# Attention stage: weighted values in two halves of 256 queries, and a reordered DMA queue

## The chip, the cores and the metric

The kernel runs on one core of a Trainium2 chip. The metric is the device time of one execution in microseconds (us). Five engines work side by side and meet at semaphores: TensorE (PE, its weight loads apart as PEld), VectorE (DVE), ScalarE (ACT), GpSimd (POOL), and SyncE (SP), whose queue issues all DMAs here.

## The reference

The input x is 16 batches of 1024 tokens with 256 channels. It is normalised, and two branches are multiplied and added to it: grouped-query attention with 16 heads of 16 channels in 4 groups, and a gated feed-forward block.

```python
xn = _layernorm(x)
scores = jnp.einsum('bqhd,bkhd->bhqk', q, k) * SCALE      # q, k, v from xn; 4 heads share one k and v
weights = jax.nn.softmax(scores, axis=-1)
out = jnp.einsum('bhqk,bkhd->bqhd', weights, v).reshape(B, T, 256)
s = out @ Wo
g = silu(ffn(xn))                                          # hidden width 768, int weights / 127
return x + s * g
```

## The kernel before

A first stage (some 778 us) computes q, k, v and the gate for all tokens and puts them in device memory. The change doesn't touch it. The second stage, `attend`, does the attention of one batch after another.

**Slots.** A batch has 8 half steps `hs`: 4 groups `g` of 4 heads, each with 2 halves of 512 queries. A half step has 8 key tiles `kt` of 128 keys. One key tile of one half step is a slot `s`; there are 64 in a batch and 1024 in all. In a slot TensorE computes four scores (one head each, 128 keys by 512 queries, line 896) into three rotating PSUM banks, and ScalarE reads each with an exponential into `probs` (line 999), a ring of NR = 4 slots. A score waits until the bank's last use, three uses before, has been read (`s_read`).

**Weighted values.** `weighted_values` (line 907) multiplies `probs` by the values, four float32 matmuls of 128 x 32 weights and 512 columns, one for each head, side by side in four column tiles of the array. They accumulate over the 8 key tiles in bank 3 (`O_BANK`). They come LAG = 2 slots late, behind the second score of a slot. At the first key tile they wait for `o_copied`: ScalarE has copied the sums of the half step before out of that bank (`copy_outputs`, line 973), which it does in slot 1 of a half step (kt = LAG - 1), behind the third exponential.

**Maxima.** The softmax subtracts each query's maximum. It is computed a group ahead: each slot holds two max scores (line 123, each a pair of matmuls, 128 queries by 1024 keys, in a ring of two pairs of banks), and VectorE reduces each (line 152). In a half step's slot 2 (`TURN_KT`) TensorE turns the maxima of a half step (line 916); ScalarE reads them twice, as float32 `max_turned` and as the float16 high part (lines 981 and 982), and GpSimd subtracts for the low part (line 1047). SyncE sends both parts into rows of `q_stack` (`send_max`, line 843), so that the score matmul itself subtracts the maximum. The first score of the next half step waits for them (`max_in`).

**Projection.** The output projection of the batch before is done in 8 slots, s = 5, 8, 11, ... 26 (line 925, behind the slot's fourth score); ScalarE copies its result (line 990) and GpSimd multiplies by the gate and adds x (lines 1061 and 1063).

**SyncE's queue** is in program order. For each group: `load_step` (19 DMAs: q and k parts and v of a group for the batch to come, or at g = 0 group 3 of this batch; lines 101, 103 and 104) behind a wait for the weighted values; then for each half: `send_outputs` (line 812), at the first half step of a batch `gather_outputs` of the batch before (lines 818 and 822, behind a wait for the landing of the outputs), `send_max`, and `spread_inverses` (lines 827 and 831: the inverses of the softmax sums go out, and come back spread over partitions, once `invert_sums`, line 1020 on VectorE, has made them). TensorE's order is this, and the sections below speak of its places:

```python
for j in range(PER_GROUP):
    scores(b, s, j)
    if j % 2 == 0 and has_maxima(b, hs):
        maxima.max_scores(pe, next_g, half, 2 * kt + j // 2, use, use)
    if j == 1:
        late_values(b, s)
if turns_maxima(b, s):
    turn_max(b, s)
if b and s in PROJECT:
    project(b - 1, *PROJECT[s], S_USE[b, s, "project"])
```

Of the kernel before, what the change touches and what calls it, by code (L numbers as in the profile page):

```python
# [27 lines left out]
BANK = 512  # L28
# [672 lines left out]
def attend(nc, psum, ident, maxima, x, w_o, gate_in, outputs, inverses, out, batches):  # L701
# [56 lines left out]
    with ExitStack() as ctx:  # L758
# [23 lines left out]
        max_split = sem("max_split")  # L782
        gated = sem("gated")
# [14 lines left out]
        read0, av0, copied0, stored0, norm0, o_sent0 = S_BANKS, NR, 1, 16, 2, 16  # L798
# [4 lines left out]
        def _(sp):  # L803
# [44 lines left out]
            for b in range(batches):  # L848
                for g in range(GROUPS):
                    if not (b == batches - 1 and g > 0):  # L850

                        sp.wait_ge(av_done, SLOTS * b + HALVES * KT * g + av0)
                        maxima.load_step(sp, b + (g > 0), (g + GROUPS - 1) % GROUPS)
                    for half in range(HALVES):
                        hs = HALVES * g + half
                        if hs:
                            send_outputs(b, hs - 1)
                        elif b:
                            send_outputs(b - 1, HALF_STEPS - 1)
                            gather_outputs(b - 1, 1)  # L860
# [6 lines left out]
                        if hs == 0 and b:  # L867
                            spread_inverses(b - 1, 1)
# [17 lines left out]
        def _(pe):  # L886
# [13 lines left out]
            def weighted_values(b, s):  # L900

                kt, g = s % KT, s // KT // HALVES
                pe.wait_ge(s_read, S_USE[b, s, PER_GROUP - 1] + 1 + read0)
                if kt == 0:
                    pe.wait_ge(o_copied, HALF_STEPS * b + s // KT + copied0)
                for j in range(PER_GROUP):
                    ins = pe.matmul(psum[32 * j:32 * j + 32, O_BANK], maxima.v_ones[:, g, kt],  # L907
                                    probs[:, kt % NR, HEAD_AT[j]], start=(kt == 0), stop=(kt == KT - 1))
# [20 lines left out]
            def late_values(b, s):  # L929

                if s >= LAG:
                    weighted_values(b, s - LAG)
                elif b:
                    weighted_values(b - 1, s - LAG + SLOTS)
# [3 lines left out]
            for b in range(batches):  # L938
                for s in range(SLOTS):
# [7 lines left out]
                    for j in range(PER_GROUP):  # L947
# [4 lines left out]
                        if j == 1:  # L952
                            late_values(b, s)
                    if turns_maxima(b, s):
                        turn_max(b, s)
                    if b and s in PROJECT:
                        project(b - 1, *PROJECT[s], S_USE[b, s, "project"])
            for s in range(SLOTS - LAG, SLOTS):
                weighted_values(batches - 1, s)
# [4 lines left out]
        def _(act):  # L964
# [3 lines left out]
            def copy_outputs(b, hs):  # L968

                g, half = hs // HALVES, hs % HALVES  # L970
                act.wait_ge(av_done, SLOTS * b + KT * (hs + 1) + av0)
# [3 lines left out]
            def read_maxima(b, s):  # L975
# [4 lines left out]
                act.wait_ge(maxima.max_in[half], 2 * MAX_ROWS * 16 * (step // HALVES) + maxima.MAX_IN0)  # L980
                nc.scalar.activation(max_turned[:, half], turned, ACT.Copy, scale=1.0 / maxima.MAX_UNIT)
                nc.scalar.activation(maxima.max_parts[:, half, 0], turned, ACT.Copy,  # L982
# [147 lines left out]
```

## Time and profile before

| | |
|---|---|
| median of 3 runs | 3513.22 us (3499.96 to 3514.96) |
| profiled execution, its own time | 3503.45 us |
| its span, first to last instruction | 3501.6 us |
| first to last exponential of the second stage | 778.5 to 3470.2 us |
| mean granted TensorE clock | 0.984 |
| busy: TensorE / VectorE / ScalarE / GpSimd | 3313.1 / 2846.7 / 2558.3 / 662.2 us |
| reductions (line 152) | 2048, 1.219 us each |
| exponentials (line 999) | 4096, 0.602 us each |
| reciprocals (line 1020) | 32, 0.544 us each |

Each row of the profile names an engine, a line of the kernel and the operation, with what it writes and reads. "us" is time from the first start to the last end of the instructions merged in the row, and xN is their number; successive instructions of one engine overlap in part, so the distance from start to start is shorter than one record. What stands in brackets is idle time of the engine ahead of the row and what ended it.

### The profile page before, as it was taken

The page shows a single profiled execution, that of the slowest core. Times are in us where ns is not written, and L with a number is a line of the kernel's source. Part 1 is how long each engine was busy: PE and PEld are TensorE (multiplying, and loading weights), DVE is VectorE, ACT ScalarE, POOL GpSimd, SP SyncE. Part 2 cuts the span into 40 slices and gives each one's busy share as a digit, 9 for nine tenths or more (in the row PEclk, how much of TensorE's full clock was granted, in tenths as well). Part 3 has the DMA queues.
Part 4 walks back from the last instruction along what each step waited for, and adds up shares of the span by engine and source line. Part 5 has one row for each costly group of instructions (what it writes and reads, how often), then busy time and mean ns, then how long its engine had stood idle before and what let it go on. Part 6 is the DMA issues. An engine that isn't in the chain of part 4 may idle for free.

```text
span 3501.6 us, 58340 instructions
## 1 busy us (share of the span) xinstructions
PE 3313.1 (95%) x21187; PEld 1067.9 (30%) x21187; DVE 2846.7 (81%) x2999; ACT 2558.3 (73%) x5152; POOL 662.2 (19%) x776
## 2 busy tenths in 40 slices
PE   7999999979999999999999999999999999999996
PEld 3555555532222222222222222222222222222222
DVE  5555555569999989898989898989898989898982
ACT  2444444328888888888888888888888888888886
POOL 3444444410010111111010101010202020101011
PEclk9999999979999999999999999999999999999998
DMA  3222222231222222222222222222222213131311
GB/s 101 84 82 80 82 80 83 84 79 37 82 66 78 73 63 74 63 73 63 77 65 79 64 77 63 75 61 81 58 80 56 87 49 96 48 94 50 93 55 50
DMA packets 323428, 252.58 MB, mean 72 GB/s; under 512 B 126848, under 2 KB 283776, under 8 KB 323200
## 3 DMA queue, kind: packets, MB, share of 16 engines
q1 hardware_dynamic: 323200, 249.56, 24.6%
q8 instruction: 141, 2.31, 0.3%
q14 instruction: 87, 0.71, 0.1%
HBM read 155.06 MB, written 93.32 MB: 71 GB/s over the span
## 4 chain that ended last, share of the span: by engine, by line
PE 62%; SPq 6%; ACT 4%; DMA 3%; issue 2%; DVE 1%; POOL 0%; ACTq 0%; POOLq 0%
PE psum L907 26%; PE psum L896 22%; PE psum L123 10%; PE psum L925 4%; SPq L101 2%; ACT probs L999 2%; ACT o_sum L973 2%; DMA q_stack<-max_parts 1%; SPq L103 1%; DMA outputs<-o_sum 1%; DVE minus_max L152 1%; SPq L843 1%; SPq L822 0%; SPq L818 0%; SPq L104 0%
## 5 line engine op out<-in xcount | busy, mean ns | idle before, releaser
L152 DVE TENSOR_REDUCE minus_max<-psum 128x1 f32<-128x1024 f32 x2048 | 2421.9, 1219 | 263.7 <-PE psum L123 206.1
L999 ACT ACTIVATE probs<-psum 128x512 f32<-128x512 f32 x4096 | 2153.5, 602 | 427.4 <-PE psum L896 417.0
L896 PE MATMUL psum<-q_stack,k_stack 50*128 50x512 f16 x4096 | 1265.8, 385 | 99.1 <-DMA q_stack<-max_parts 40.4
L907 PE MATMUL psum<-probs,v_ones 128*32 128x512 f32 x8192 | 1099.4, 608 | 20.3 <-ACT o_sum L973 20.1
L123 PE MATMUL psum<-k_stack,q_stack 48*128 48x512 f16 x4096 | 1085.2, 388 | 19.3 <-DVE minus_max L152 18.2
L896 PEld LDWEIGHTS psum<-q_stack,k_stack 50*128 50x128 f16 x4096 | 300.5, 94 | 1438.9 <-ACT probs L999 1263.6
L1047 POOL TENSOR_TENSOR max_parts<-max_turned,max_parts 16x128 f16<-16x128 f32 x127 | 53.1, 418 | 1788.5 <-ACT max_parts L982 1788.5
L442 DVE SCALAR_TENSOR_TENSOR h_t<-psum,silu_gate 128x512 f32<-128x512 f32 x192 | 132.8, 692 | 223.6 <-ACT silu_gate L673 223.6
L564 PE MATMUL psum<-xn_high,w_half 128*128 128x512 f16 x768 | 292.2, 380 | 9.0 <-issue 9.0
L123 PEld LDWEIGHTS psum<-k_stack,q_stack 48*128 48x128 f16 x4096 | 225.6, 94 | 243.8 <-DVE minus_max L152 222.2
L564 PE MATMUL psum<-xn_low,w_half 128*128 128x512 f16 x768 | 291.9, 380 | 0.0
L496 POOL TENSOR_TENSOR h_low<-h_t,h_high 128x512 f16<-128x512 f32 x192 | 222.3, 1158 | 292.1 <-DVE h_high L445 292.1
L673 ACT ACTIVATE silu_gate<-psum 128x512 f32<-128x512 f32 x192 | 114.7, 597 | 197.5 <-PE psum L564 195.7
L907 PEld LDWEIGHTS psum<-probs,v_ones 128*32 128x32 f32 x8192 | 164.7, 108 | 287.5 <-issue 205.2
L1061 POOL TENSOR_TENSOR y_b<-y_b,gate_b 128x256 f32<-128x256 f32 x128 | 93.6, 732 | 613.5 <-ACT y_b L990 613.5
L564 PE MATMUL psum<-w_half,h_high 128*128 128x256 f16 x768 | 171.6, 273 | 1.3 <-POOL h_low L496 1.3
L564 PE MATMUL psum<-w_half,h_low 128*128 128x256 f16 x768 | 171.3, 273 | 0.0
L925 PE MATMUL psum<-wo,o_norm_t 128*128 128x256 f32 x512 | 151.8, 423 | 17.6 <-POOL o_norm_t L1054 13.8
L690 ACT ACTIVATE gate_t<-psum 128x512 f32<-128x512 f32 x64 | 38.2, 597 | 142.6 <-PE psum L564 142.6
L541 PE MATMUL psum<-xn_t,wq 128*128 128x512 f32 x256 | 116.6, 599 | 4.2 <-DVE wk L433 4.2
L925 PEld LDWEIGHTS psum<-wo,o_norm_t 128*128 128x128 f32 x512 | 92.6, 200 | 79.0 <-ACT probs L999 38.7
L445 DVE CAST h_high<-h_t 128x512 f16<-128x512 f32 x192 | 110.0, 573 | 6.5
(76 smaller groups left out, 1406.5 us busy)
## 6 DMA issues: line engine op xcount, KB each, us to landing
q_stack<-q_parts SPq DMA_DIRECT2D x768, 64.0 KB, 2.5
outputs<-o_sum SPq DMA_DIRECT2D x128, 256.0 KB, 2.4
x_t<-x SPq DMA_DIRECT2D x32, 512.0 KB, 4.5
q_parts<-parts SPq DMA_DIRECT2D x64, 256.0 KB, 2.1
gate_rows<-gate_t SPq DMA_DIRECT2D x32, 512.0 KB, 3.2
x_b<-x SPq DMA_DIRECT2D x16, 1024.0 KB, 7.6
gate_b<-gate_rows SPq DMA_DIRECT2D x16, 1024.0 KB, 9.9
o_b<-outputs SPq DMA_DIRECT2D x64, 256.0 KB
```

What stands on the lines that cost most here:

```text
L123: ins = pe.matmul(self.psum[:, self.ring_bank(at) + tile], self.q_stack[rows, g, half, j, queries], self.k_stack[rows, g, tile * BANK:(til ...
L152: self.nc.vector.tensor_reduce(self.minus_max[:, half, unit:unit + 1], self.psum[:, bank:bank + 2].rearrange("p a n -> p (a n)"), AX.X, AL ...
L442: nc.vector.scalar_tensor_tensor(h_t[:, m], psum[:, 5 + 2 * (m % 2)], H_SCALE / XN_SCALE, silu_gate[:, m % 2], ALU.mult, ALU.mult).then_in ...
L445: nc.vector.tensor_copy(h_high[:, m], h_t[:, m]).then_inc(h_high_done, 1)
L496: nc.gpsimd.tensor_tensor(h_low[:, m], h_t[:, m], h_high[:, m], ALU.subtract).then_inc(h_low_done, 1)
L541: ins = pe.matmul(psum[:, bank], wq[:, k, r * P:(r + 1) * P], xn_t[:, sub, k], start=(k == 0), stop=(k == KD - 1))
L564: ins = pe.matmul(out, lhs, rhs, start=(n == 0), stop=(n == len(products) - 1))
L673: nc.scalar.activation(silu_gate[:, m % 2], psum[:, 4 + 2 * (m % 2)], ACT.Silu, scale=WEIGHT_SCALE / XN_SCALE).then_inc(silu_done, 1)
L896: pe.matmul(psum[:, use % S_BANKS], maxima.k_stack[rows, g, kt * P:(kt + 1) * P], maxima.q_stack[rows, g, half, HEAD_AT[j]], start=True, s ...
L907: ins = pe.matmul(psum[32 * j:32 * j + 32, O_BANK], maxima.v_ones[:, g, kt], probs[:, kt % NR, HEAD_AT[j]], start=(kt == 0), stop=(kt == K ...
L925: ins = pe.matmul(psum[:, use % S_BANKS, 0:dim], o_norm_t[:, hq, k, t * P:(t + 1) * P], wo[:, k], start=(k == 0), stop=(k == 1))
L999: nc.scalar.activation(probs[:, kt % NR, j], psum[:, use % S_BANKS], ACT.Exp, scale=SCORE_SCALE).then_inc(s_read, 1)
```

## The change

Weighted values are computed in two parts of 256 queries each: the first where the whole stood, behind the second score of a slot, the second behind the fourth score, the turn and the projection. `av_done` counts twice as far. Only the first part waits for the probabilities and for `o_copied`. The copy of the outputs moves behind the fourth exponential of its slot. ScalarE reads the turned maxima once; GpSimd makes the high part from `max_turned` and then subtracts. SyncE now sends the outputs and maxima first; the gathering of a batch's second half follows the first `send_max`, its inverses are spread at the second half step in place of the first, and the loads come last. VectorE inverts these sums at slot 8 in place of slot 6.

```diff
                 for g in range(GROUPS):
-                    if not (b == batches - 1 and g > 0):
-                        sp.wait_ge(av_done, SLOTS * b + HALVES * KT * g + av0)
-                        maxima.load_step(sp, b + (g > 0), (g + GROUPS - 1) % GROUPS)
                     for half in range(HALVES):
                         hs = HALVES * g + half
                         if hs:
                             send_outputs(b, hs - 1)
                         elif b:
                             send_outputs(b - 1, HALF_STEPS - 1)
-                            gather_outputs(b - 1, 1)
+                        if hs == 1 and b:
+                            spread_inverses(b - 1, 1)
                         if hs == HALF_STEPS - 1:
                             gather_outputs(b, 0)
                         if turns_maxima(b, KT * hs + TURN_KT):
                             send_max(b, hs)
                         if hs == HALF_STEPS - 1:
                             spread_inverses(b, 0)
                         if hs == 0 and b:
-                            spread_inverses(b - 1, 1)
+                            gather_outputs(b - 1, 1)
+                        if half == 0 and not (b == batches - 1 and g > 0):
+                            sp.wait_ge(av_done, 2 * (SLOTS * b + HALVES * KT * g) + av0)
+                            maxima.load_step(sp, b + (g > 0), (g + GROUPS - 1) % GROUPS)
...
-            def weighted_values(b, s):
+            def weighted_values(b, s, part):
                 kt, g = s % KT, s // KT // HALVES
-                pe.wait_ge(s_read, S_USE[b, s, PER_GROUP - 1] + 1 + read0)
-                if kt == 0:
+                queries = slice(part * BANK // 2, (part + 1) * BANK // 2)
+                if part == 0:
+                    pe.wait_ge(s_read, S_USE[b, s, PER_GROUP - 1] + 1 + read0)
+                if kt == 0 and part == 0:
                     pe.wait_ge(o_copied, HALF_STEPS * b + s // KT + copied0)
                 for j in range(PER_GROUP):
-                    ins = pe.matmul(psum[32 * j:32 * j + 32, O_BANK], maxima.v_ones[:, g, kt],
-                                    probs[:, kt % NR, HEAD_AT[j]], start=(kt == 0), stop=(kt == KT - 1))
+                    ins = pe.matmul(psum[32 * j:32 * j + 32, O_BANK, queries], maxima.v_ones[:, g, kt],
+                                    probs[:, kt % NR, HEAD_AT[j], queries],
+                                    start=(kt == 0 and part == 0), stop=(kt == KT - 1), skip_group_check=True)
                 ins.then_inc(av_done, 1)
...
                         if j == 1:
-                            late_values(b, s)
+                            late_values(b, s, 0)
                     if turns_maxima(b, s):
                         turn_max(b, s)
                     if b and s in PROJECT:
                         project(b - 1, *PROJECT[s], S_USE[b, s, "project"])
+                    late_values(b, s, 1)
...
                 act.wait_ge(s_filled, use + 1)
-                act.wait_ge(maxima.max_in[half], 2 * MAX_ROWS * 16 * (step // HALVES) + maxima.MAX_IN0)
-                nc.scalar.activation(max_turned[:, half], turned, ACT.Copy, scale=1.0 / maxima.MAX_UNIT)
-                nc.scalar.activation(maxima.max_parts[:, half, 0], turned, ACT.Copy,
-                                     scale=1.0 / maxima.MAX_UNIT).then_inc(s_read, 1)
+                if HALF_STEPS * b + s // KT:
+                    act.wait_ge(max_split, HALF_STEPS * b + s // KT)
+                nc.scalar.activation(max_turned[:, half], turned, ACT.Copy, scale=1.0 / maxima.MAX_UNIT).then_inc(s_read, 1)
...
-                        if kt == LAG - 1 and j == 2:
+                        if kt == LAG - 1 and j == 3:
                             if hs:
                                 copy_outputs(b, hs - 1)
...
-                    if kt == 6 and hs == 0 and b:
+                    if kt == 0 and hs == 1 and b:
                         invert_sums(b - 1, 1)
...
                 pool.wait_ge(s_read, use + 1 + read0)
+                pool.wait_ge(maxima.max_in[half], 2 * MAX_ROWS * 16 * (step // HALVES) + maxima.MAX_IN0)
+                nc.gpsimd.tensor_copy(maxima.max_parts[:, half, 0], max_turned[:, half]).then_inc(high_split, 1)
+                pool.wait_ge(high_split, HALF_STEPS * b + s // KT + 1)
                 nc.gpsimd.tensor_tensor(maxima.max_parts[:, half, 1], max_turned[:, half], maxima.max_parts[:, half, 0],
                                         ALU.subtract).then_inc(max_split, 1)
```

The other waits on `av_done` (`copy_outputs`, the exponentials) and its start value `av0` are doubled in the same way.

## Rows read from the trace of the kernel before

**Rows 1.** The page's first part, busy time of each engine:

```profile
PE 3313.1 (95%) x21187; PEld 1067.9 (30%) x21187; DVE 2846.7 (81%) x2999; ACT 2558.3 (73%) x5152; POOL 662.2 (19%) x776
```

**Rows 2.** Exponentials in five stretches: count, duration in ns, first and last start:

```profile
L999 ACT ACTIVATE probs<-psum x256: 569/597/632, 778.5 to 938.6; 128x512 f32<-128x512 f32 x128
...
L999 ACT ACTIVATE probs<-psum x33: 569/597/632, 1723.7 to 1743.5; 128x512 f32<-128x512 f32 x33
...
L999 ACT ACTIVATE probs<-psum x33: 569/597/645, 1655.6 to 1677.6; 128x512 f32<-128x512 f32 x33
...
L999 ACT ACTIVATE probs<-psum x3585: 569/597/646, 938.6 to 3302.1; 128x512 f32<-128x512 f32 x200
...
L999 ACT ACTIVATE probs<-psum x257: 569/597/645, 3302.1 to 3470.2; 128x512 f32<-128x512 f32 x129
```

**Rows 3.** Timeline of an ordinary slot (start, us, engine, line); line 896 in the page:

```profile
2241.44 0.39 PE L896 MATMUL psum<-q_stack,k_stack 50*128 50x512 f16 x1
2241.44 0.60 PE L123 MATMUL psum<-k_stack,q_stack 48*128 48x512 f16 x2
...
2241.86 2.06 ACT L999 ACTIVATE probs<-psum 128x512 f32<-128x512 f32 x4 [0.33 <-PE psum L896]
...
2242.52 0.39 PE L896 MATMUL psum<-q_stack,k_stack 50*128 50x512 f16 x1
...
2242.83 1.07 PE L907 MATMUL psum<-probs,v_ones 128*32 128x512 f32 x8
...
2243.83 0.39 PE L896 MATMUL psum<-q_stack,k_stack 50*128 50x512 f16 x1
...
L896 PEld LDWEIGHTS psum<-q_stack,k_stack 50*128 50x128 f16 x4096 | 300.5, 94 | 1438.9 <-ACT probs L999 1263.6
```

**Rows 4.** Reductions in the timeline; line 907 in the page:

```profile
2235.32 1.22 DVE L152 TENSOR_REDUCE minus_max<-psum 128x1 f32<-128x1024 f32 x1
...
2236.81 2.36 DVE L152 TENSOR_REDUCE minus_max<-psum 128x1 f32<-128x1024 f32 x2 [0.28 <-PE psum L123]
...
L907 PE MATMUL psum<-probs,v_ones 128*32 128x512 f32 x8192 | 1099.4, 608 | 20.3 <-ACT o_sum L973 20.1
```

**Rows 5.** Queue at a batch's start, waits for maxima, a window with the clock:

```profile
1616.84 0.81 SPq L101 DMA_DIRECT2D q_stack<-q_parts  x2
...
1625.64 0.58 SPq L812 DMA_DIRECT2D outputs<-o_sum  x1
...
1630.90 2.74 SPq L843 DMA_DIRECT2D q_stack<-max_parts  x4
...
PEld psum L896 <- DMA q_stack<-max_parts: 48.4, 16, 4.0
...
1636.00:1638.00 2.00, 1.74 (x8) 0.33 (x12) 0.60 (x1) 1.04 (x2) 0.00 (x0) 0.50 0.08 18
```

**Rows 6.** Timeline, passes of 256 columns in two column tiles:

```profile
22.86 1.08 PE L548 MATMUL psum<-xn_t,wk 128*64 128x256 f32 x8
```

**Rows 7.** Timeline of a projection and the score behind it:

```profile
2004.05 1.13 PE L925 MATMUL psum<-wo,o_norm_t 128*128 128x256 f32 x4
...
2005.11 0.39 PE L896 MATMUL psum<-q_stack,k_stack 50*128 50x512 f16 x1
```

**Rows 8.** Timeline from a copy of outputs to the turn:

```profile
2234.45 0.58 ACT L973 COPY o_sum<-psum 128x512 f32<-128x512 f32 x1
...
2235.18 1.06 PE L907 MATMUL psum<-probs,v_ones 128*32 128x512 f32 x8 [0.18 <-ACT o_sum L973]
...
2236.71 0.28 PE L916 MATMUL psum<-ident,minus_max 128*16 128x128 f32 x1
...
2237.24 0.09 PEld L896 LDWEIGHTS psum<-q_stack,k_stack 50*128 50x128 f16 x1 [0.45 <-ACT probs L999]
```

**Rows 9.** The groups of GpSimd's operations in the page:

```profile
L1047 POOL TENSOR_TENSOR max_parts<-max_turned,max_parts 16x128 f16<-16x128 f32 x127 | 53.1, 418 | 1788.5 <-ACT max_parts L982 1788.5
...
L496 POOL TENSOR_TENSOR h_low<-h_t,h_high 128x512 f16<-128x512 f32 x192 | 222.3, 1158 | 292.1 <-DVE h_high L445 292.1
```

More of the change, by code:

```diff
@@ L782, in attend @@
         max_split = sem("max_split")
+        high_split = sem("high_split")
         gated = sem("gated")
@@ L794, in attend @@
         stored = sem("stored")
-        read0, av0, copied0, stored0, norm0, o_sent0 = S_BANKS, NR, 1, 16, 2, 16
+        read0, av0, copied0, stored0, norm0, o_sent0 = S_BANKS, 2 * NR, 1, 16, 2, 16
         block = ctx.enter_context(nc.Block())
@@ L927, in project, with late_values @@
                 ins.then_inc(s_filled, 1)
-            def late_values(b, s):
+            def late_values(b, s, part):
                 if s >= LAG:
-                    weighted_values(b, s - LAG)
+                    weighted_values(b, s - LAG, part)
                 elif b:
-                    weighted_values(b - 1, s - LAG + SLOTS)
+                    weighted_values(b - 1, s - LAG + SLOTS, part)
             pe.wait_ge(wo_in, 16)
@@ L957, in _ @@
                         project(b - 1, *PROJECT[s], S_USE[b, s, "project"])
+                    late_values(b, s, 1)
             for s in range(SLOTS - LAG, SLOTS):
-                weighted_values(batches - 1, s)
+                for part in range(2):
+                    weighted_values(batches - 1, s, part)
             for n in range(KT):
@@ L970, in copy_outputs @@
                 g, half = hs // HALVES, hs % HALVES
-                act.wait_ge(av_done, SLOTS * b + KT * (hs + 1) + av0)
+                act.wait_ge(av_done, 2 * (SLOTS * b + KT * (hs + 1)) + av0)
                 act.wait_ge(o_sent[half], 16 * (GROUPS * b + g) + o_sent0)
@@ L994, in _ @@
                     hs, kt = s // KT, s % KT
-                    act.wait_ge(av_done, SLOTS * b + s - NR + 1 + av0)
+                    act.wait_ge(av_done, 2 * (SLOTS * b + s - NR + 1) + av0)
                     for j in range(PER_GROUP):
```

## The prediction, before the change was timed

> **What bounds the kernel now.** I read the first part of the page first [rows 1]: TensorE is recorded busy for 95% of the span, VectorE 81%, ScalarE 73%. Matmul records overlap, so 95% doesn't make TensorE the bound; the place to look is one slot (one key tile of one half step) of the second stage. The starts of the exponentials give its length [rows 2]. A step of 8 slots without a projection takes 1743.5 - 1723.7 = 19.8 us; one with three projections 22.0, so a projection costs (22.0 - 19.8) / 3 = 0.73. Batches 1 to 14 take (3302.1 - 938.6) / 14 = 168.8 us each. Of these 8 x 19.8 + 8 x 0.73 = 164.3 are accounted for; 4.5 us a batch are something else.
>
> An ordinary slot takes 2.39 us (2243.83 - 2241.44 in the timeline [rows 3]). Four exponentials take 2.06 us, so 0.485 from one to the next, and before them ScalarE idled 0.33 for a score. The loop that sets 2.39 goes through both engines. The third exponential of a slot frees a bank, the next slot's second score waits for it (such waits end 1263.6 us of idle time ahead of line 896's weight loads in the whole trace), 0.31 later the weighted values start, 1.00 later the third score, 0.42 after that its exponential, and 0.65 after that the bank is free: 0.31 + 1.00 + 0.42 + 0.65 = 2.38. VectorE is nearly as tight: two reductions back to back take 2.36, one 1.22, so 1.14 from one to the next and 2.28 a slot [rows 4]. ScalarE alone would need 4 x 0.485 = 1.94.
> The 4.5 us are at each batch's start. SyncE issues 19 loads from 1616.84, the outputs at 1625.64, waits for their landing, gathers, and only at 1630.90 sends the maxima, for which TensorE has been waiting (48.4 us over 16 times); behind that wait, from 1636 to 1638, the clock was granted at 0.50, the 1.2 GHz level [rows 5].
>
> **Weighted values in halves.** Now 8 matmul passes (float32 takes two) take 1.00 from their first start to the next score. The last of the 8 starts 1.07 - 0.61 = 0.46 after the first [rows 3, 4]. Two max scores of 512 columns in one array half, 0.60 together and 0.385 alone, start 0.215 apart, and as long is what a float32 pass of 256 should take; four pairs of such passes in two column tiles confirm 0.23, (1.08 - 0.38) / 3 [rows 6]. After the last of the projection's four, which starts 1.13 - 0.38 = 0.75 after the first, the next score starts 1.06 - 0.75 = 0.31 later [rows 7]. With 0.215 of streaming less, a half's last pass starts 0.46 - 0.215 = 0.245 after its first, and a half is 0.245 + 0.31 = 0.555. TensorE's half slot is then 0.215 (a score and a max score share the array, a second such pair follows) + 0.31 + 0.555 = 1.08, a slot 2.16, against 1.97 for the undivided order (3 x 0.22 + 0.31 + 1.00). So the change costs TensorE 0.19 a slot, two added drains included, and takes the 1.00 out of ScalarE's loop: it becomes 0.31 + 0.555 + 0.42 + 0.65 = 1.94, as long as the exponentials themselves. What ends last is VectorE: 2.28 a slot, with only 2.28 - 2.16 = 0.12 of slack for TensorE. Bounds of a half: 0.46 (0.245 + 0.215, nothing lost on leaving it) and 1.00 (the row of a whole one); I take 0.555, as the 256 column rows show it.
>
> What entering costs is in the same rows: a score 0.22 after a score, but 0.31 after it when weighted values come, so 0.09 lost, and as much on leaving (0.31 behind a pass of 0.22). The Trainium skill (TensorEngine Tiling (Array Packing), Key Properties) says that changing the tiling mode, and not only the tile, drains TensorE, which speaks against this change: four changes a slot in place of two. The trace agrees: 0.09 each. With these drains the sum below is 3272; if the added two cost nothing, TensorE's slack a slot would be 0.12 + 2 x 0.09 = 0.30, 24 x 0.30 regained in place of 24 x 0.12, and 4.3 us a batch less: about 3205.
>
> **VectorE's idle time.** TensorE can be 0.37 late before VectorE idles: a max score may start when the reduction two before has ended (1.22 + 0.05), takes 0.60 + 0.04 at most, and is needed at 2.28; 2.28 - 1.27 - 0.64 = 0.37. What makes TensorE late:
> - A projection, placed ahead of the second half: 1.06 more [rows 7], 8 a batch, all by slot 26.
> - The copy of the outputs, now behind the fourth exponential. Counted from the first max score of slot 1, the scores start at -0.06, 0.22, 1.08 and 1.36, the exponentials at 0.36, 0.85, 1.50 and 1.98; the copy at 2.47 ends at 3.05 (0.58 long), and the first half of slot 2 wants to start at 2.81. So TensorE waits 0.25 to 0.3, where it now waits 0.18 [rows 8]. The copy's own semaphore is no limit: the second half of slot 1 ends at 2.3. Behind the waiting half lie the third score and second max score; they come 0.25 late, within the 0.37.
> - The turn: its record is 0.28 against 0.38 for a pass with 0.31 behind it, so 0.21. After it a score now starts 0.53 later, but waits for ScalarE; 0.53 is the upper bound, 0.11 the lower (half of 0.22). Together with the copy 0.46 at each slot 2 of a half step.
>
> From slot 2 to slot 26 of a batch: 8 x 1.06 + 4 x 0.46 = 10.3 of lateness, less 24 x 0.12 = 2.9 regained, less 0.37: 7.0 us idle. The four later turns give 0.46 - 0.37 = 0.09 each, 0.4. VectorE's work is 128 x 1.14 = 145.9, and two reciprocals of 0.54 (the table's): 147.0. A batch takes 147.0 + 7.4 = 154.4, against 168.8.
>
> **The queue and GpSimd.** At a batch's start, counted from its first exponential: outputs at about 5.5 (slot 1 starts at 2.3, its copy ends 3.05 later), maxima split at 7.3 (the turn's slot starts at 4.6; with reads and splits some 2.7), their four sends (2.74) out by 10, landed by 13 at the 3 us a landing that the stalled one took (issued by 1633.6, TensorE running again in the window from 1636); slot 8 starts at 18 or later, so the wait and the low clock go. Behind them come the gather (three issues, to 12) and 19 loads of 8.8 us (to 21); their data are first read 32 slots later, and the next outputs are copied only at 23. The moved spreading of inverses comes then: an issue, a landing, two issues, 4 us in all, so the second maxima leave at 27 and land by 33, for slot 16 at 39. If that cover were gone it would be the 4.5 us again. POOL's added copy stands between turn and send: 0.42 like its neighbour's, at most 1.2 (a 128 x 512 one) [rows 9], against 5 us of cover. ScalarE loses one of two reads of 0.25, 0.15 apart; nothing waits for that.
>
> **Sum.** Batches 1 to 14: 14 x 14.4 = 202. Batch 0 has no projections: now 160.6 (778.5 to 938.6 and 0.5), of which 2.2 is its start; then 145.9 + 0.5 + 0.7 + 2.2 = 149.3, a gain of 11. The last batch (168.1 now) has 16 slots without max scores, which go at ScalarE's 1.94: 32.3 with copies and turns in place of 36.6; 154.4 - 4.3 = 150.1, a gain of 18. The first stage and the tail stay. 202 + 11 + 18 = 231. The profiled execution took 3503.45 (span 3501.6), the median of the runs shown is 3513, 0.3% above it. 3503 - 231 = 3272; I say 3275.
>
> **Rivals.**
> - **TensorE becomes the bound (20%).** 95% busy and a slack of 0.12 speak for it, the 0.23 of the pass rows against it. At 0.65 a half, a batch is 128 x (0.525 + 0.65) + 8.5 + 3.7 = 162.6, the total about 3400; at 0.60 VectorE still leads and the total is about 3305.
> - **The halves change nothing (7%).** Some other wait keeps slots at 2.39 (the same half of the slot already waits for VectorE), and only the queue's reorder counts: 3503 - 15 x 4.5 = 3436.
> - **Slower (4%).** One mechanism: a half doesn't cost half. From 0.71 a half, 128 x 1.235 + 12.2 = 170.3 passes today's batch by 0.5% and more; if a half took 1.00 as a whole does, a batch would be 207 and the total near 4100. Against it stand the 256 column rows.
> - **All lateness hidden (6%).** VectorE at 147 a batch and nothing more: about 3160.
> - The forecast: 63%. Its own range, with the halves from 0.50 to 0.60 and the turn from 0.11 to 0.53: 3230 to 3345. The turn at its upper bound adds 0.32 eight times a batch, 2.6 us, 40 in all.
>
> Between 3240 and 3400 lie the forecast and most of the first rival: 8 in 10. Faster by over 0.5% (about what a measurement of this kernel can tell from no change): all but the slower case and the worst of the first rival, 0.94; within 0.5% 0.02; slower 0.04.
>
> **What would show it.** Right: weighted values in groups of 8 with 0.55 to the next score; ordinary slots at 2.28 with VectorE unbroken; exponentials waiting for scores as before, but weight loads no longer for exponentials; no wait for the maxima at a batch's start, the clock near 1.00 all through; idle time of VectorE of 0.6 to 0.7 behind projections. Wrong: a half above 0.60, ordinary slots longer than 2.30, a stall of more than 0.3 for the copy at slot 2 of each half step, or a new wait for the maxima at the second half step of a batch, behind the moved spreading of inverses.

## The result, and the profile after

The changed kernel takes 3309.77 us (median of 4 runs, 3308.56 to 3311.31), against 3506.59 for the kernel before in the runs beside it (3496.36 to 3514.96): a ratio of 0.944, 95% interval 0.9409 to 0.9471. The profiled execution's span is 3307.1 us. The prediction was 3275, range 3240 to 3400: a gain of 231 us was worked out, and 197 came.

First the page, the granted clock, and the group of the weighted values, as in [rows 1, 4]:

```profile
PE 3187.4 (96%) x29379; PEld 1101.2 (33%) x29379; DVE 2777.6 (84%) x2999; ACT 2591.3 (78%) x5025; POOL 697.7 (21%) x903
...
core 0: 3307.1 us, clock 0.990
...
L911 PE MATMUL psum<-probs,v_ones 128*32 128x256 f32 x16384 | 1309.2, 391 | 50.3 <-ACT o_sum L980 50.3
```

TensorE is still recorded busy nearly all the time, VectorE and ScalarE more than before, in a shorter span. The idle time ahead of the weighted values has grown from 20.3 to 50.3 us, all of it for the copy (L980).

The exponentials (L1005 now) in a step without projections, in one with three, in batches 1 to 14 and in the last batch, as in [rows 2] (a count of 33 there has the last exponential of the slot before in it, a count of 32 here hasn't):

```profile
L1005 ACT ACTIVATE probs<-psum x32: 592/597/632, 1656.8 to 1674.6; 128x512 f32<-128x512 f32 x32
...
L1005 ACT ACTIVATE probs<-psum x32: 592/597/618, 1596.9 to 1616.7; 128x512 f32<-128x512 f32 x32
...
L1005 ACT ACTIVATE probs<-psum x3584: 592/597/658, 928.7 to 3122.3; 128x512 f32<-128x512 f32 x200
...
L1005 ACT ACTIVATE probs<-psum x256: 592/597/658, 3123.0 to 3276.2; 128x512 f32<-128x512 f32 x128
```

The step without projections runs from 1656.8 to the next one's first exponential at 1675.3, 18.5 us in place of 19.8; the one with three from 1596.9 to 1618.45, 21.5 in place of 22.0. Batches 1 to 14 take (3123.0 - 928.7) / 14 = 156.7 each, against 168.8 before and 154.4 predicted.

The timeline of TensorE in two slots, the second with a projection, which answers to [rows 3, 7]:

```profile
1566.51 0.64 PE L911 MATMUL psum<-probs,v_ones 128*32 128x256 f32 x8
1567.08 0.39 PE L898 MATMUL psum<-q_stack,k_stack 50*128 50x512 f16 x1
...
1567.31 0.38 PE L898 MATMUL psum<-q_stack,k_stack 50*128 50x512 f16 x1
1567.62 0.64 PE L911 MATMUL psum<-probs,v_ones 128*32 128x256 f32 x8
...
1568.73 1.13 PE L930 MATMUL psum<-wo,o_norm_t 128*128 128x256 f32 x4
1569.79 0.64 PE L911 MATMUL psum<-probs,v_ones 128*32 128x256 f32 x8
```

From one half's first row to the next's is 1567.62 - 1566.51 = 1.11, so an ordinary slot takes 2.22: 0.57 from a half to the next score, 0.23 to the score that closes the pair, 0.31 to the next half. No row has idle time in brackets: TensorE waits for nothing. The projection adds 1.06 (1568.73 to 1569.79). VectorE in ordinary slots, as in [rows 4]:

```profile
1667.72 6.87 DVE L152 TENSOR_REDUCE minus_max<-psum 128x1 f32<-128x1024 f32 x6
```

Six reductions without a pause, (6.87 - 1.22) / 5 = 1.13 from one to the next, 2.26 a slot. TensorE's 2.22 is 0.04 shorter; the ring of two pairs of banks takes that up until the next copy, turn or projection holds TensorE, and VectorE catches up.

Slot 2 of a half step, copy and turn, as in [rows 8] and, for GpSimd, [rows 9]:

```profile
1661.05 0.59 ACT L980 COPY o_sum<-psum 128x512 f32<-128x512 f32 x1
...
1661.79 0.64 PE L911 MATMUL psum<-probs,v_ones 128*32 128x256 f32 x8 [0.42 <-ACT o_sum L980]
...
1662.90 0.28 PE L921 MATMUL psum<-ident,minus_max 128*16 128x128 f32 x1
...
1663.11 0.64 PE L911 MATMUL psum<-probs,v_ones 128*32 128x256 f32 x8
...
1663.68 0.39 PE L898 MATMUL psum<-q_stack,k_stack 50*128 50x512 f16 x1
...
1664.07 0.28 POOL L1054 CAST max_parts<-max_turned 16x128 f16<-16x128 f32 x1 [17.68 <-ACT max_turned L989]
```

TensorE waits until 1661.79 for the copy; the half before it started at 1660.19 and one half slot is 1.11, so this one was due at 1661.30 and waits 0.49. The turn takes 0.21 (1662.90 to 1663.11) and no bank is waited for behind it. GpSimd's added copy takes 0.28.

SyncE's queue at a batch's start (its first exponential is at 1555.45), as in [rows 5]:

```profile
1560.61 0.32 SPq L813 DMA_DIRECT2D outputs<-o_sum  x1
1563.81 2.72 SPq L844 DMA_DIRECT2D q_stack<-max_parts  x4
...
1568.53 0.93 SPq L101 DMA_DIRECT2D q_stack<-q_parts  x2
...
1578.80 0.42 SPq L104 DMA_DIRECT2D v_ones<-v_rows  x1
1581.20 0.34 SPq L813 DMA_DIRECT2D outputs<-o_sum  x1
...
1584.66 0.67 SPq L844 DMA_DIRECT2D q_stack<-max_parts  x1
...
1573.00:1575.00 2.00, 2.00 (x24) 0.55 (x24) 2.00 (x3) 1.94 (x4) 0.00 (x0) 1.00 0.75 95
```

The maxima leave at 1563.81, 8.4 us into the batch, where in the kernel before they left 17.8 us into it (1630.90, in a batch that began at 1613.1); the loads end at 1579.2, the next outputs go at 1581.2. The last row is a window ahead of slot 8, which starts at 1575.3: behind the busy times of the five engines stands the granted clock, 1.00. No wait for the maxima is left in the trace.

### The profile page after: what moved, and what is told of

Read it like the earlier page. It is cut to its first block, busy times and chain, and to the rows that moved or that the text cites. A ratio compares the mean times of both kernels' runs of the same rounds, so it can differ in the third digit from the quotient of the medians.

```text
span 3307.1 us, 74850 instructions
## 1 busy us (share of the span) xinstructions
PE 3187.4 (96%) x29379; PEld 1101.2 (33%) x29379; DVE 2777.6 (84%) x2999; ACT 2591.3 (78%) x5025; POOL 697.7 (21%) x903
## 4 chain that ended last, share of the span: by engine, by line
PE 59%; ACT 15%; issue 2%; DMA 0%; POOL 0%; ACTq 0%; DVE 0%; POOLq 0%; SPq 0%
PE psum L911 29%; PE psum L898 16%; ACT probs L1005 13%; PE psum L123 10%; PE psum L930 4%; ACT o_sum L980 2%; PE psum L921 1%; DMA inv_wide<-inverses 0%; ACTq L1004 0%; DMA inverses<-inv_b 0%; POOL y_b L1070 0%; DMA wo<-w_o 0%; DVE minus_max L152 0%; POOL o_norm_t L1063 0%; POOL y_b L1072 0%
## 5 line engine op out<-in xcount | busy, mean ns | idle before, releaser
L152 DVE TENSOR_REDUCE minus_max<-psum 128x1 f32<-128x1024 f32 x2048 | 2351.6, 1216 | 143.7 <-PE psum L123 116.1
L1005 ACT ACTIVATE probs<-psum 128x512 f32<-128x512 f32 x4096 | 2194.0, 597 | 193.4 <-PE psum L898 121.9
L911 PE MATMUL psum<-probs,v_ones 128*32 128x256 f32 x16384 | 1309.2, 391 | 50.3 <-ACT o_sum L980 50.3
L898 PE MATMUL psum<-q_stack,k_stack 50*128 50x512 f16 x4096 | 1249.7, 383 | 4.9 <-DMA wo<-w_o 4.8
L123 PE MATMUL psum<-k_stack,q_stack 48*128 48x512 f16 x4096 | 1224.4, 385 | 15.7 <-DVE minus_max L152 14.5
L911 PEld LDWEIGHTS psum<-probs,v_ones 128*32 128x32 f32 x16384 | 326.5, 108 | 849.1 <-issue 428.2
L898 PEld LDWEIGHTS psum<-q_stack,k_stack 50*128 50x128 f16 x4096 | 251.8, 93 | 866.9 <-ACT probs L1005 739.4
L1054 POOL CAST max_parts<-max_turned 16x128 f16<-16x128 f32 x127 | 35.5, 280 | 1645.1 <-ACT max_turned L989 1645.1
L123 PEld LDWEIGHTS psum<-k_stack,q_stack 48*128 48x128 f16 x4096 | 218.4, 94 | 33.0 <-DVE minus_max L152 30.2
L660 ACT CAST parts<-psum 128x512 f16<-128x512 f32 (+1 forms) x96 | 49.4, 514 | 89.5 <-PE psum L541 75.4
```

The lines of the kernel that those rows point to most:

```text
L123: ins = pe.matmul(self.psum[:, self.ring_bank(at) + tile], self.q_stack[rows, g, half, j, queries], self.k_stack[rows, g, tile * BANK:(til ...
L152: self.nc.vector.tensor_reduce(self.minus_max[:, half, unit:unit + 1], self.psum[:, bank:bank + 2].rearrange("p a n -> p (a n)"), AX.X, AL ...
L898: pe.matmul(psum[:, use % S_BANKS], maxima.k_stack[rows, g, kt * P:(kt + 1) * P], maxima.q_stack[rows, g, half, HEAD_AT[j]], start=True, s ...
L911: ins = pe.matmul(psum[32 * j:32 * j + 32, O_BANK, queries], maxima.v_ones[:, g, kt], probs[:, kt % NR, HEAD_AT[j], queries], start=(kt == ...
L1005: nc.scalar.activation(probs[:, kt % NR, j], psum[:, use % S_BANKS], ACT.Exp, scale=SCORE_SCALE).then_inc(s_read, 1)
```

## The experiments

Each time below is a median beside runs of the kernel before on the same chip, with the ratio of the two. The kernel before took 3506.59 beside the changed kernel and 3503.16 to 3506.85 beside the experiments, so a difference between an experiment and the changed kernel holds to some 3 us.

**The queue's part.** First the old order of SyncE's queue in the changed kernel:

```diff
+                    if not (b == batches - 1 and g > 0):
+                        sp.wait_ge(av_done, 2 * (SLOTS * b + HALVES * KT * g) + av0)
+                        maxima.load_step(sp, b + (g > 0), (g + GROUPS - 1) % GROUPS)
                     for half in range(HALVES):
...
-                    if kt == 0 and hs == 1 and b:
+                    if kt == 6 and hs == 0 and b:
                         invert_sums(b - 1, 1)
```

> The changed kernel with SyncE's old order (loads first, then outputs, gather, maxima, inverses) and the old place of the sums' inversion. Theory A, the queue's part is a stall of its own at each batch's start: the wait for maxima and the low clock come back at slots 7 and 8, and since slots are now shorter the maxima come later still against slot 8: 5 to 6 us a batch, 15 times, 3385 to 3400 in all; ordinary slots stay at 2.22. Theory B, part of the gain in ordinary slots comes from the queue: slots elsewhere grow too and the total passes 3410.

Measured: 3428.02 us, ratio 0.9773 (0.9753 to 0.9793), 118 us more than the changed kernel. Its waits and two windows at a batch's start:

```profile
PEld psum L897 <- DMA q_stack<-max_parts: 99.2, 42, 5.8
...
1612.00:1614.00 2.00, 0.42 (x4) 0.13 (x4) 0.00 (x0) 0.00 (x0) 0.00 (x0) 0.83 0.08 17
1614.00:1616.00 2.00, 2.00 (x16) 0.33 (x12) 1.22 (x1) 1.09 (x2) 0.00 (x0) 0.50 0.19 60
```

and its batches 1 to 14:

```profile
L1004 ACT ACTIVATE probs<-psum x3584: 590/597/653, 932.2 to 3234.6; 128x512 f32<-128x512 f32 x200
```

The next batch begins 0.7 after that last start, so a batch takes (3235.3 - 932.2) / 14 = 164.5, 7.8 more. TensorE waits 99.2 us in place of [rows 5]'s 48.4, and in 42 places in place of 16: shorter slots reach slot 8 sooner, and now the maxima are late at some other half steps too. Behind the wait the clock is granted at 0.50 again. So the stall comes back, and costs more than I had expected. The total passes the 3410 from which I would have said that slots elsewhere grow as well; they don't. This half step has no such wait, and from 1698.9 to the next one's first exponential at 1717.4 it takes 18.5, as in the changed kernel:

```profile
L1004 ACT ACTIVATE probs<-psum x32: 591/597/629, 1698.9 to 1716.7; 128x512 f32<-128x512 f32 x32
```

Then the new order alone, in the kernel before (whole weighted values at their old place, ScalarE's two reads):

```diff
-                    if not (b == batches - 1 and g > 0):
-                        sp.wait_ge(av_done, SLOTS * b + HALVES * KT * g + av0)
-                        maxima.load_step(sp, b + (g > 0), (g + GROUPS - 1) % GROUPS)
...
                         if hs == 0 and b:
-                            spread_inverses(b - 1, 1)
+                            gather_outputs(b - 1, 1)
+                        if half == 0 and not (b == batches - 1 and g > 0):
+                            sp.wait_ge(av_done, SLOTS * b + HALVES * KT * g + av0)
+                            maxima.load_step(sp, b + (g > 0), (g + GROUPS - 1) % GROUPS)
...
```

> The kernel before with SyncE's new order and the moved inversion alone; weighted values stay whole. Theory A: the 4.5 us a batch go, 15 times, so 68 us less than before: about 3438; ordinary slots stay at 2.39. Theory B (the reorder only makes sense with the halves, the stall moves to the next wait): less than 30 us.

Measured: 3449.23, ratio 0.9839 (0.9822 to 0.9857): 58 us less than before. Batches 1 to 14 (L1000 is the exponential):

```profile
L1000 ACT ACTIVATE probs<-psum x3585: 570/597/642, 938.3 to 3249.2; 128x512 f32<-128x512 f32 x200
```

(3249.2 - 938.3) / 14 = 165.1 a batch, 3.7 less than before where I had put 4.5. The two parts don't add up: alone the halves with their small edits give 79 us (3506.85 to 3428.02), alone the queue 58, together 197. Each is worth more with the other: with the halves in place the old order costs 118, 60 more than without them, and TensorE's wait for the maxima is 99.2 - 48.4 = 51 us longer, since shorter slots make the late maxima later.

**Which engine ends last.** The second part with 32 columns in place of 256, which leaves 224 queries of each half step out:

```diff
-                queries = slice(part * BANK // 2, (part + 1) * BANK // 2)
+                queries = slice(part * BANK // 2, part * BANK // 2 + (BANK // 2 if part == 0 else 32))
```

> The changed kernel, but the second part of the weighted values has 32 columns in place of 256 (224 queries of each half step are left out); its place, its waits, its weight loads and its two changes of tiling mode stay. Each of its two passes loses 224 columns, 2 x 0.19 = 0.37 us a slot of TensorE. If TensorE's length is what ends last, the slot falls from 2.22 to VectorE's 2.26 a slot averaged over a batch, with nothing left idle behind projections: a batch at 147 to 149, total 3150 to 3190. If VectorE already set the pace in ordinary slots, as the prediction had it, they stay as they are and only the idle time behind projections goes: the same floor, but the ordinary slots would not get shorter than now.

Measured: 3305.28, ratio 0.9419 (0.9396 to 0.9441), no shorter than the changed kernel. The exponentials of batch 0, from the end of batch 1 to the end of batch 14, and of a half step without projections; then windows of batch 0, of the start of batch 1 and of a later batch (behind the busy times stands the clock, 0.50, 1.00, or a mean of the two):

```profile
L1005 ACT ACTIVATE probs<-psum x256: 592/597/632, 778.8 to 985.4; 128x512 f32<-128x512 f32 x128
...
L1005 ACT ACTIVATE probs<-psum x3343: 592/597/645, 1136.5 to 3116.0; 128x512 f32<-128x512 f32 x197
...
L1005 ACT ACTIVATE probs<-psum x33: 592/597/632, 1695.8 to 1714.2; 128x512 f32<-128x512 f32 x33
...
900.00:920.00 20.00, 19.92 (x147) 4.35 (x145) 14.70 (x12) 13.80 (x27) 0.69 (x2) 0.50 0.50 155
...
1000.00:1020.00 20.00, 19.31 (x176) 6.33 (x168) 16.22 (x15) 15.38 (x32) 2.91 (x4) 0.79 0.60 97
...
1700.00:1720.00 20.00, 19.14 (x211) 5.79 (x213) 19.91 (x19) 18.70 (x38) 0.70 (x2) 1.00 0.56 175
```

In batch 0 the clock stayed at 0.50, 1.2 GHz, the whole time, though TensorE was busy 19.92 of 20 us; the batch took 207 us. So the total says nothing of this question. The later batches take (3116.0 - 1136.5) / 3342 = 0.5923 an exponential, and 256 of these are 151.6: 0.38 a slot less of TensorE is worth only 5 us a batch. Nearly all of the 5 comes from the four half steps with projections; in the one with three it is 1.6 (19.9 in place of 21.5). A half step without projections takes 1714.2 - 1695.8 = 18.4 in place of 18.5, though TensorE has 3.0 less to do in it. There VectorE has taken over (busy 19.91 of 20 us in the last window), as the rival theory of this run says: its own 8 x 2.26 = 18.1, and some 0.3 around copy and turn. These 0.3 in each of eight half steps, and 4.8 more behind projections, are what holds 151.6 above VectorE's 64 x 2.26 = 144.6. Expected was 147 to 149: I had put both at almost nothing.

Then VectorE relieved, half of the columns reduced:

```diff
-                                     self.psum[:, bank:bank + 2].rearrange("p a n -> p (a n)"), AX.X, ALU.max,
+                                     self.psum[:, bank:bank + 2, 0:BANK // 2], AX.XY, ALU.max,
```

> The changed kernel, but each reduction reads half of the keys' columns (the maxima are over 512 of 1024 keys), so VectorE needs about 0.6 in place of 1.13 a reduction. Theory T, TensorE sets the pace (its 2.22 a slot, 1.06 a projection, 0.70 for copy and turn): no change within 10 us, 3297 to 3310. Theory V, the prediction's (VectorE ends last in ordinary slots, TensorE has slack of 0.12 a slot): a batch falls to TensorE's 150 and the total to about 3215.

Measured: 3291.44, ratio 0.9386 (0.937 to 0.9403), 18 us less. An ordinary half slot, and batches 1 to 14:

```profile
1652.89 0.64 PE L911 MATMUL psum<-probs,v_ones 128*32 128x256 f32 x8
1652.99 0.69 DVE L152 TENSOR_REDUCE minus_max<-psum 128x1 f32<-128x512 f32 x1 [0.42 <-PE psum L123]
...
1653.99 0.64 PE L911 MATMUL psum<-probs,v_ones 128*32 128x256 f32 x8
...
L1005 ACT ACTIVATE probs<-psum x3584: 591/597/653, 915.6 to 3104.6; 128x512 f32<-128x512 f32 x200
```

VectorE now idles 0.42 ahead of each reduction, and a half slot takes 1653.99 - 1652.89 = 1.10 to 1.11 as before. A batch takes (3104.6 + 0.6 - 915.6) / 14 = 156.4 (the next begins 0.6 behind the last start), 0.3 less. Of the 18 us, 12 come ahead of the second stage's first exponential (766.3 in place of 778.6), where the first group's maxima are reduced one after another. In the batches theory T holds: TensorE's length and its waits are enough for the pace, and VectorE at half its work changes next to nothing. With the run before it this says that in a half step without projections the two engines stand side by side: work taken from either alone gains 0.1 at most.

**What the halves do.** Both parts side by side behind the second score:

```diff
                         if j == 1:
                             late_values(b, s, 0)
+                            late_values(b, s, 1)
...
-                    late_values(b, s, 1)
```

> The changed kernel with both parts side by side behind the second score: the same instructions, two changes of tiling mode a slot fewer, but TensorE is away from the scores for 0.31 + 1.02 at a time. If the gain of the halves is that they take this time out of ScalarE's loop, ordinary slots go back to 0.31 + 1.02 + 0.42 + 0.65 = 2.40 and the total to about the queue's gain alone, 3450. If it were only fewer or shorter matmuls that count, the slot would get shorter by the 0.18 of two drains, to 2.04, or to VectorE's 2.26.

Measured: 3505.7, ratio 1.0004 (0.999 to 1.0017), not the 3450 expected. The timeline of an ordinary slot, and the weighted values of a slot 2:

```profile
1733.92 0.39 PE L898 MATMUL psum<-q_stack,k_stack 50*128 50x512 f16 x1
...
1735.31 1.07 PE L911 MATMUL psum<-probs,v_ones 128*32 128x256 f32 x16
...
1736.32 0.39 PE L898 MATMUL psum<-q_stack,k_stack 50*128 50x512 f16 x1
...
1736.74 0.60 ACT L1005 ACTIVATE probs<-psum 128x512 f32<-128x512 f32 x1 [0.33 <-PE psum L898]
...
1730.03 1.07 PE L911 MATMUL psum<-probs,v_ones 128*32 128x256 f32 x16 [0.67 <-ACT o_sum L980]
```

It is the slot of [rows 3] again: 1736.32 - 1733.92 = 2.40, ScalarE idle for 0.33. So it is the place of the second half, not its size, that counts. That the total is above 3450 comes from slots 2 and 3 of a half step: a step without projections takes 20.4 in place of 19.8 to 19.9. TensorE waits there 0.67 for the copy, which stands behind the fourth exponential, where in the kernel before, with the copy behind the third, it waits 0.18 [rows 8]: 0.49 more, nearly all of the difference. So the queue's gain isn't undone; what the copy's later place costs with an undivided block hides it. The copy back behind the third exponential was not run in this form.

**The small edits.** ScalarE's second read put back (GpSimd only subtracts):

```diff
...
-                nc.scalar.activation(max_turned[:, half], turned, ACT.Copy, scale=1.0 / maxima.MAX_UNIT).then_inc(s_read, 1)
+                nc.scalar.activation(max_turned[:, half], turned, ACT.Copy, scale=1.0 / maxima.MAX_UNIT)
+                nc.scalar.activation(maxima.max_parts[:, half, 0], turned, ACT.Copy,
+                                     scale=1.0 / maxima.MAX_UNIT).then_inc(s_read, 1)
...
-                nc.gpsimd.tensor_copy(maxima.max_parts[:, half, 0], max_turned[:, half]).then_inc(high_split, 1)
...
```

> The changed kernel, but ScalarE again reads the turned maxima twice (high part on ScalarE), GpSimd only subtracts. Both theories: 0.15 more of ScalarE in slot 2 of a half step; ScalarE has slack there, so within 5 us of the changed kernel, 3305 to 3315. If ScalarE's chain of copy, exponentials and turn ends last in slot 2, 0.15 x 127 = 19 us more.

Measured: 3310.55, ratio 0.9442 (0.9429 to 0.9455): no difference from the changed kernel. That edit is neutral.

The copy back behind the third exponential:

```diff
-                        if kt == LAG - 1 and j == 3:
+                        if kt == LAG - 1 and j == 2:
                             if hs:
                                 copy_outputs(b, hs - 1)
```

> The changed kernel with the copy of the outputs back behind the third exponential of slot 1; it must still wait for the second part of the last weighted values, which ends at 1.80 in its slot. Theory T, TensorE's length plus its waits is the total, and the wait for the copy (0.49 a half step) is part of it: the copy starts at about 1.85 to 1.9 in place of 2.02, so the wait is 0.12 to 0.17 shorter, 128 times, 15 to 22 us less: 3288 to 3295; unless the fourth exponential, now behind the copy, holds up a score. Theory V, VectorE sets the pace and hides the wait: no change.

Measured: 3331.89, ratio 0.95 (0.9486 to 0.9513), 22 us more, where 15 to 22 less were expected:

```profile
PE psum L911 <- ACT o_sum L980: 28.7, 112, 0.4
...
ACT o_sum L980 <- PE psum L911: 45.2, 125, 1.3
```

The wait of TensorE for the copy did fall, from 50.3 to 28.7 us in total; but ScalarE itself now waited for the weighted values ahead of the copy, 45.2 us in total, with the fourth exponential behind it. My rule that only TensorE's own wait counts was too simple here: what is queued behind the copy counts as well. So this edit of the change is a gain of 22.

**The wait for the copy.** The copy with 32 columns (`o_sum` is set to one by GpSimd beforehand):

```diff
-                nc.scalar.copy(o_sum[:, half], psum[:, O_BANK]).then_inc(o_copied, 1)
+                nc.scalar.copy(o_sum[:, half, 0:32], psum[:, O_BANK, 0:32]).then_inc(o_copied, 1)
...
```

> The changed kernel, but the copy of the outputs takes 32 of its 512 columns (the other sums are left out and stand at one), about 0.2 in place of 0.58. Its place and its semaphores stay. Theory T: the wait at slot 2 of each half step falls from 0.49 to about 0.1, and a half step without projections from 18.46 towards VectorE's floor of 8 x 2.262 = 18.10, the others by 0.38: about 0.36 to 0.38 x 127 = 46 us less, 3260 to 3270. If VectorE holds TensorE up before that (it already held a max score in the run with the first part behind the third score), less: 3280 and more.

Measured: 3261.46, ratio 0.9311 (0.9297 to 0.9325), 48 us less, as expected. Its wait (L912 is the matmul of the weighted values) and a step without projections:

```profile
PE psum L912 <- ACT o_sum L982: 0.5, 2, 0.3
...
L1007 ACT ACTIVATE probs<-psum x32: 592/594/598, 1642.8 to 1660.2; 128x512 f32<-128x512 f32 x32
```

The wait has gone from 50.3 to 0.5 us, and the step from 18.5 to 18.1 (from 1642.8 to the next step's first exponential at 1660.9), which is VectorE's 8 x 2.26. So the wait costs 0.4 a half step net, and VectorE's length is the next floor. It held both engines up, which is why this gains where less work for either alone gained next to nothing.

An attempt to hide the wait: in slot 2 the first half stands behind the third score.

```diff
-                        if j == 1:
+                        if j == (2 if kt == LAG else 1):
                             late_values(b, s, 0)
```

> The changed kernel, but in slot 2 of each half step, where the first part of the weighted values waits for the copy, that part stands behind the third score in place of the second. Theory T: the third score and its max score (0.22) run inside the wait, the wait falls from 0.49 to 0.27, and every half step is 0.22 shorter: 127 x 0.22 = 28 us less, about 3282. Theory V: no change in half steps without projections. The third score could wait for a bank instead, and then the gain is smaller.

Measured: 3324.39, ratio 0.9481 (0.9468 to 0.9495), 15 us more. Slot 2's start:

```profile
1666.91 3.48 DVE L152 TENSOR_REDUCE minus_max<-psum 128x1 f32<-128x1024 f32 x3
...
1667.37 0.59 ACT L980 COPY o_sum<-psum 128x512 f32<-128x512 f32 x1
...
1668.19 0.39 PE L123 MATMUL psum<-k_stack,q_stack 48*128 48x512 f16 x2 [0.26 <-DVE minus_max L152]
...
1668.51 0.64 PE L911 MATMUL psum<-probs,v_ones 128*32 128x256 f32 x8
```

The second max score (L123) waits until 1668.19 for VectorE, which works without a pause; TensorE has nothing else in the meantime and is idle for 0.26, and only then can the half go. The wait for the copy turned into a wait for the ring, and a longer one.

Copying in two halves, each as soon as its columns are complete, stays open: ScalarE would read the bank while TensorE writes the other half of it, and it wasn't tried.

Last, both parts of slot 1 side by side, so that the bank is complete earlier, and the copy behind the second exponential:

```diff
                         if j == 1:
                             late_values(b, s, 0)
+                            if kt == LAG - 1:
+                                late_values(b, s, 1)
...
-                    late_values(b, s, 1)
+                    if kt != LAG - 1:
+                        late_values(b, s, 1)
...
-                        if kt == LAG - 1 and j == 3:
+                        if kt == LAG - 1 and j == 1:
```

> The changed kernel, but in slot 1 of a half step both parts stand side by side behind the second score, so that the bank is complete earlier, and the copy goes behind the second exponential. Theory T: the copy runs from 1.15 to 1.75 of its slot, the third exponential comes 0.55 later, the second score of slot 2 waits for it until 2.27 and the first part starts at 2.58 in place of 2.76; where slot 1 has a projection, the copy no longer waits for it. 0.18 x 127 = 23 us less, about 3287. Against it: the run with the copy behind the third exponential was 22 us slower since later exponentials held up scores; if that goes on here, 3310 to 3330.

Measured: 3293.38 (3290.75 to 3293.99), ratio 0.9402 (0.9389 to 0.9415), 16 us less than the changed kernel by the medians and 13 by the ratios, and the shortest that leaves nothing out. Slots 1 and 2:

```profile
1655.05 1.07 PE L911 MATMUL psum<-probs,v_ones 128*32 128x256 f32 x16
...
1656.19 0.58 ACT L983 COPY o_sum<-psum 128x512 f32<-128x512 f32 x1
...
1657.33 0.39 PE L898 MATMUL psum<-q_stack,k_stack 50*128 50x512 f16 x1 [0.23 <-ACT probs L1008]
...
1657.65 0.64 PE L911 MATMUL psum<-probs,v_ones 128*32 128x256 f32 x8
```

The copy starts 1.19 after its slot's first exponential (1655.00) in place of 2.02. TensorE no longer waits for it, but its second score waits 0.23 for a bank, and the half goes at 1657.65, 2.65 in place of 2.76 into it.

## Why the prediction was right, and where it missed

- **The way and the size: right, the size too large by a sixth.** That it came so near is luck in part. The engine named as the last one was not, and this cost little only because TensorE's 2.22 and VectorE's 2.26 a slot lie 0.04 apart; and the misses of the sum, below, go both ways.
- **The halves take the 1.00 out of ScalarE's loop: right.** Ordinary slots fell below 2.39, and with the halves side by side they are back at 2.40.
- **The half, 0.555: it measures 0.57.** The entry of 0.31 and the 0.31 behind the last pass are as read, but the eight starts of a half spread over 0.26, not 0.245, and a pair of scores takes 0.23, not 0.215. TensorE's half slot is 1.11, not 1.08. The Trainium skill (TensorEngine Tiling (Array Packing), Key Properties) says that a change of the tiling mode drains TensorE. The trace agrees as far as it goes: with four changes a slot, 0.08 to 0.09 is lost at each (0.31 in place of 0.23 or 0.22). The data type changes at the same places, from float16 to float32 and back, and no run tells the two apart.
- **VectorE ends last, with 0.12 a slot of slack for TensorE: this step failed.** The 1.14 was read from a pair of reductions; undisturbed ones lie 1.13 apart, and TensorE's 2.22 is just below 2.26. In place of the 0.12, TensorE has none, and its own length with its waits is the batch: 64 x 2.22 + 8 x 1.06 + 8 x 0.70 = 156.2, of 156.7. VectorE halved changed that by 0.3. That is the first rival's mechanism, at a half of 0.57 and not the 0.65 that I gave it; it had 20%, the forecast's 63%. VectorE is no more than a step behind: with TensorE's work cut it sets the pace at 18.4 a half step in place of 18.5.
- **The projection, 1.06: exactly that.** The turn, 0.21: exactly that.
- **The wait for the copy, 0.25 to 0.3: it is 0.49.** The copy was to end 0.24 after the half is due; it ends at 1661.64, 0.34 after it, since slots are shorter than the 2.28 used, and then 0.15 pass to the half's first row, of which I had allowed 0.06 at most. With the turn that is 0.70 a half step in place of 0.46, 8 x 0.24 = 1.9 us a batch. The smaller slack is worth as much, 24 x 0.08 = 1.9, and shorter reductions give 128 x 0.01 = 1.3 back: 2.5 of the prediction's own terms, against the 2.3 by which a batch was missed. By the prediction's own list, a stall of more than 0.3 for the copy was a sign of being wrong, and it came.
- **Two more signs didn't come.** Weight loads of the scores were to wait no longer for exponentials; the trace still has 739.4 us of that in place of 1263.6, though TensorE's matmuls show no idle time there. Exponentials were to wait for scores as before; they do so for 121.9 us in place of 417.0.
- **The queue: right in mechanism.** Maxima at 8.4 into the batch (7.3 was expected), loads ended by 23.8 (21), the second maxima sent at 29.2 (27), and no new wait for them. Its 4.5 a batch were 3.7 alone. With the halves in place its loss costs 7.8, which the rival of the queue alone did not need, but which the text on its cover ("the 4.5 us again") had too small.
- **GpSimd's copy hidden: right,** 0.28 in place of 0.42, and no wait for the maxima came of it; ScalarE's read was neutral.
- **First and last batch.** A gain of 11 was predicted for batch 0, and 160.6 - (928.7 - 778.6) = 10.5 is measured (778.6 is the second stage's first exponential after); for the last 18 were predicted, and 168.1 - 0.5 (the distance to its first exponential) - (3276.2 - 3123.0) = 14.4 are measured.

## What to carry to other kernels

When a long piece of work on one engine starves another through a short ring of buffers, cut it and put the pieces apart: side by side they left an ordinary slot at 2.40, apart they brought it to 2.22. A total can hide that: with the pieces side by side it was back at the old time (ratio 1.0004) for another reason, a longer wait at every eighth slot. When two engines come out within 5% of each other by such a sum, neither is "the bound" yet: read the interval from a long unbroken run of the operation, and add up each engine's own length with its waits. And a change that shortens the rhythm makes every transfer with a fixed lead later against it, so price a queue's order at the new rhythm, not at the old.

## What the runs showed of the hardware that was not expected

With less work in each slot (the second part at 32 columns) TensorE's clock, granted at 0.50 when the second stage began, stayed there for all of batch 0, 207 us, and the first 22 of batch 1, though TensorE was recorded busy 19.92 of 20 us at that level. In the changed kernel it was at 1.00 from 11 us into batch 0, which took 150. In the later window of the run with 32 columns it is at 1.00 with the same instructions. So leaving work out of TensorE cost 207 - 150 = 57 us in this one batch; with 2 more in batch 1 and 5 in the last batch, where the clock fell again, that hid the gain of 5 us in each of the thirteen others.
